# A graph layer with normalisation: x, b2 and d2 folded into the neighbours' sums, and every second product block of 20 steps split into f32r parts

### What does this kernel compute?

```python
def lap_mul(A, x):
    d = 1.0 / jnp.sqrt(jnp.sum(A, axis=-1))
    return d[:, None] * (A @ (d[:, None] * x))

z = leaky_relu(lap_mul(adj, x) @ W1 + b1, 0.1)
sq = jnp.sum(z * z, axis=-1)
d2 = jnp.maximum(sq[:, None] + sq[None, :] - 2.0 * (z @ z.T), 0.0)
S = jnp.exp(-jnp.sqrt(d2 + 1e-10) / 2)
S = jnp.where(ranks_of_row(S) < 4, S, 0.0)      # the four largest of each row
out = layernorm(x + lap_mul(S + adj, x) @ W2 + b2)
```

### What does the change do?

`SLOTS_TAIL` goes from 4 to 5 and `in_parts` now holds for the odd blocks of steps 36 to 55 too. For these ScalarE makes the high part and VectorE the low part, of the block and of the rows of `ycur`. x is loaded into `gsum` in four transfers when the scores are done, each sum begins by adding b2 to it, the weights are multiplied by d2, and `norm` is one multiply-add by d2 that reads the product from PSUM. The loops of the last part are unrolled.

```diff
--- before.py
+++ after.py
@@ -100,7 +100,8 @@
     STEPS = NG * GT
     HEAD = HEAD_STEPS * STEP_BLOCKS
     BLOCKS = STEPS * STEP_BLOCKS
-    SLOTS_TAIL = 4
+    SLOTS_TAIL = 5
+    PARTS_END = (NG - 1) * GT * STEP_BLOCKS
 
     order = list(range(NG - EARLY, NG)) + list(range(NG - EARLY))
     early_tiles = range((NG - EARLY) * GT, NT)
@@ -123,7 +124,7 @@
         return next(e for e in range(FIRST_SCAN, SCANS) if units_by(2 * e + 1) > unit)
 
     def in_parts(n):
-        return n < HEAD and n % BPG == BPG - 1
+        return n < PARTS_END and n % BPG == BPG - 1
 
     table_at = {}
     for e in range(FIRST_SCAN, SCANS):
...
@@ -318,6 +323,12 @@
         s23 = maker(both)
         lent = ExitStack()
         ring2 = maker(lent)("ring2", [P, R2, WB])
+        lent.close()
+        lent = ExitStack()
+        sl = maker(lent)
+        t_high = sl("t_high", [P, 2, WB], F32R)
+        ty_high = sl("ty_high", [P, 2, TPB, D], F32R)
+        ty_low = sl("ty_low", [P, 2, TPB, D], F32R)
         lent.close()
         ring_low = s23("ring_low", [P, R2, WB], F32R)
         cand = s23("cand", [P, EARLY * GT, NQ * TOP])
@@ -354,20 +365,21 @@
         sr = maker(right)
         gsum = y1
 
-        a_tail = sr("a_tail", [P, SLOTS_TAIL, WB], F32, "right")
+        lent = ExitStack()
+        a_tail = maker(lent)("a_tail", [P, SLOTS_TAIL, WB], F32, "right")
+        lent.close()
+        tail_low = sr("tail_low", [P, SLOTS_TAIL, WB], F32R, "right")
         rows4 = sr("rows4", [P, 2, 4 * KNN, D], F32, "right")
         xt_last = sr("xt_last", [P, GT * P], F32, "right")
         ofin = sr("ofin", [P, 2, IBS, BLK], F32, "right")
         b2b = sr("b2b", [P, D], F32, "right")
         s_c = sr("s_c", [P, 2, 4 * KNN], F32, "right")
-        d2_f = sr("d2_f", [P, GT], F32, "right")
         stats = sr("stats", [P, GT, 6], F32, "right")
         mv = sr("mv", [P, GT, 2], F32, "right")
         sd = sr("sd", [P, GT], F32, "right")
         rstd = sr("rstd", [P, GT], F32, "right")
         eps_c = sr("eps_c", [P, 1], F32, "right")
 
-        xb = sr("xb", [P, 2, GT, D], F32, "right")
         res = sr("res", [P, GT, D], F32, "right")
         y_out = sr("y_out", [P, 2, GT, D], F32, "right")
         right.close()
@@ -699,6 +711,13 @@
             act.dma_start(xt_last[:], xT[:, order[NG - 1] * GT * P:(order[NG - 1] + 1) * GT * P]).then_inc(xt_last_loaded, 16)
             exp_group(NG - 1)
 
+            act.dma_start(b2b[:], b2.partition_broadcast(P)).then_inc(b2_loaded, 16)
+            act.wait_ge(quarter_free, SCANS)
+            act.wait_ge(prod_ready, HEAD // BPG + IBS)
+            for k in range(NQ):
+                tiles = slice(k * NT // NQ, (k + 1) * NT // NQ)
+                act.dma_start(gsum[:, k * QW:(k + 1) * QW].rearrange("p (t f) -> p t f", f=D), x_t[:, tiles, :]
+                              ).then_inc(gx_loaded[k], 16)
 
             def scaled_tail(p):
                 act.wait_ge(xg_loaded[p % 2], 16 * (p // 2 + 1))
@@ -709,31 +728,41 @@
                                          scale=d2_all[:, t:t + 1])
                 ins.then_inc(ycur_tail, 1)
 
-            scaled_tail(NG - 2)
-            scaled_tail(NG - 1)
-
-            def norm_load(q, par):
-                act.dma_start(xb[:, par], x_t[:, ds(q * GT, GT), :]).then_inc(xb_loaded[par], 16)
+            first_p = HEAD_STEPS // GT
+            def high_rows(p):
+                if p < NG - 2:
+                    act.wait_ge(ycur_ready, p + 1)
+                else:
+                    act.wait_ge(ycur_tail, p - (NG - 2) + 1)
+                act.activation(ty_high[:, p % 2], ycur[:, p % 2, TPB:, :], ACT.Copy).then_inc(yhigh_tail, 1)
+
+            def high_block(n):
+                c = n // BPG
+                slot, landed, count = a_slot(n)
+                if c - HEAD // BPG >= 2:
+                    act.wait_ge(prod_ready, c - 1 + IBS)
+                act.wait_ge(landed, count)
+                act.activation(t_high[:, c % 2], slot, ACT.Copy).then_inc(thigh_ready, 1)
+
+            act.wait_ge(prod_ready, HEAD // BPG + IBS)
+            for p in range(first_p, NG - 2):
+                high_rows(p)
+            for n in range(HEAD, PARTS_END):
+                if n == (NG - 3) * GT * STEP_BLOCKS + 16:
+                    scaled_tail(NG - 2)
+                    high_rows(NG - 2)
+                if n == (NG - 2) * GT * STEP_BLOCKS + 16:
+                    scaled_tail(NG - 1)
+                if in_parts(n):
+                    high_block(n)
 
             act.wait_ge(pool_consts, CONSTS + 1)
 
-            def finish(q, par, more):
+            for q in range(GT):
                 act.wait_ge(var_ready, q + 1)
                 act.activation(sd[:], mv[:, :, 1], ACT.Sqrt, bias=eps_c[:]).then_inc(sd_ready, 1)
                 act.wait_ge(y_ready, q + 1)
-                act.dma_start(out_t[:, ds(q * GT, GT), :], y_out[:, par]).then_inc(y_stored[par], 16)
-                if more:
-                    norm_load(q + 2, par)
-
-            act.dma_start(b2b[:], b2.partition_broadcast(P)).then_inc(b2_loaded, 16)
-            norm_load(0, 0)
-            norm_load(1, 1)
-            with act.Fori(0, (GT - 2) // 2) as half_q:
-                q = half_q * 2
-                finish(q, 0, True)
-                finish(q + 1, 1, True)
-            finish(GT - 2, 0, False)
-            finish(GT - 1, 1, False)
+                act.dma_start(out_t[:, q * GT:(q + 1) * GT, :], y_out[:, q % 2]).then_inc(y_stored[q % 2], 16)
             for par in range(2):
                 act.wait_ge(y_stored[par], 16 * (GT // 2 + 1))
 
@@ -864,16 +893,23 @@
                 k = b * TPB + jt
                 acols = slice(jt * BLK, (jt + 1) * BLK)
                 if in_parts(n):
-                    if jt == 0:
-                        pe.wait_ge(yparts, 2 * (g + 1))
-                    if jt % 2 == 0:
-                        pe.wait_ge(alow_ready, 2 * (n // BPG) + jt // 2 + 1)
-                    yh, yl = yhigh[:, g % 2, jt, :], ylow[:, g % 2, jt, :]
-                    ah, al = ahigh[:, acols], ring_low[:, n % R2, acols]
+                    if n < HEAD:
+                        if jt == 0:
+                            pe.wait_ge(yparts, 2 * (g + 1))
+                        if jt % 2 == 0:
+                            pe.wait_ge(alow_ready, 2 * (n // BPG) + jt // 2 + 1)
+                        yh, yl = yhigh[:, g % 2, jt, :], ylow[:, g % 2, jt, :]
+                        ah, al = ahigh[:, acols], ring_low[:, n % R2, acols]
+                    else:
+                        if jt == 0:
+                            pe.wait_ge(ylow_tail, g - HEAD_STEPS // GT + 1)
+                            pe.wait_ge(tlow_ready, (n - HEAD) // BPG + 1)
+                        yh, yl = ty_high[:, g % 2, jt, :], ty_low[:, g % 2, jt, :]
+                        ah, al = t_high[:, n // BPG % 2, acols], tail_low[:, (n - HEAD) % SLOTS_TAIL, acols]
                     pe.matmul(pp[:, par, c, :], yh, ah, start=False, stop=False)
                     pe.matmul(pp[:, par, c, :], yl, ah, start=False, stop=False)
                     mm = pe.matmul(pp[:, par, c, :], yh, al, start=False, stop=(k == GT - 1))
-                    if jt == 1:
+                    if jt == 1 and n < HEAD:
                         mm.then_inc(ahalf_used, 1)
                 else:
                     mm = pe.matmul(pp[:, par, c, :], ycur[:, g % 2, k, :], a[:, acols],
@@ -1145,30 +1181,57 @@
 
             def sum_neighbours(s, par):
 
-                dve.tensor_copy(s_c[:, par, :], s_all[:, ds(s * (4 * KNN), 4 * KNN)]).then_inc(scal_ready, 1)
+                tiles = [P, 4, KNN]
+                dve.tensor_tensor(s_c[:, par, :].rearrange("p (t k) -> p t k", k=KNN),
+                                  s_all[:, s * 4 * KNN:(s + 1) * 4 * KNN].rearrange("p (t k) -> p t k", k=KNN),
+                                  d2_all[:, 4 * s:4 * s + 4].unsqueeze(2).to_broadcast(tiles), ALU.mult
+                                  ).then_inc(scal_ready, 1)
+                if s == 0:
+                    dve.wait_ge(b2_loaded, 16)
+                dve.wait_ge(gx_loaded[s // 4], 16)
+                four = gsum[:, s * 4 * D:(s + 1) * 4 * D].rearrange("p (t f) -> p t f", f=D)
+                dve.tensor_tensor(four, four, b2b[:].unsqueeze(1).to_broadcast([P, 4, D]), ALU.add).then_inc(gs_step, 1)
                 dve.wait_ge(scal_ready, s + 1)
                 dve.wait_ge(gathered[par], (s - par) * (4 * KNN * 8) + 16 * 4 * KNN)
                 for k in range(KNN):
-                    if k:
-                        dve.wait_ge(gs_step, s * 3 + k)
+                    dve.wait_ge(gs_step, s * 4 + k + 1)
                     for i in range(4):
-                        to = gsum[:, ds(s * (4 * D) + i * D, D)]
+                        to = gsum[:, (4 * s + i) * D:(4 * s + i + 1) * D]
                         j = i * KNN + k
-                        if k == 0:
```

(67 more changed lines are left out.)

### What does the profiler show before the change?

How to read it: one execution, slowest core, us unless ns; L and a number is a source line. 1 busy time by engine, 2 the same in 40 slices (tenths; PEclk the granted TensorE clock), 3 DMA queues, 4 the chain that set the end, 5 groups by cost and what they waited for, 6 DMA issues and landing times.

```text
span 2811.7 us, 23542 instructions
## 1 busy us (share of the span) xinstructions
PE 2565.3 (91%) x8068; PEld 1497.8 (53%) x8068; DVE 2106.7 (75%) x2280; ACT 1144.7 (41%) x1259; POOL 838.7 (30%) x654
## 2 busy tenths in 40 slices
PE   0457989999999999996999999999999999999997
PEld 0123434444445655554677776777777676444443
DVE  5888877666534867558999999999999998223277
ACT  0000000000003655447877888787888876000000
POOL 0000000000000000000555555555554553677750
PEclk9779999999999999999999999999999999999998
DMA  9999988776636444541344443444444444999996
GB/s 370 395 393 412 388 345 327 286 326 275 285 143 224 150 180 180 209 172 60 105 165 165 150 168 139 172 150 157 157 156 166 150 152 172 360 359 367 360 332 200
DMA packets 123173, 662.40 MB, mean 236 GB/s; under 512 B 14256, under 2 KB 39344, under 8 KB 47536
## 3 DMA queue, kind: packets, MB, share of 16 engines
q1 hardware_dynamic: 95776, 627.28, 58.8%
q0 software_dynamic: 10352, 24.66, 2.8%
q10 hardware_dynamic: 16928, 8.98, 1.1%
HBM read 652.48 MB, written 8.39 MB: 235 GB/s over the span
## 4 chain that ended last, share of the span: by engine, by line
PE 52%; issue 33%; DVE 6%; POOL 5%; ACT 3%; DMA 0%; POOLq 0%; DVEq 0%; ACTq 0%
PE pp L879 14%; PE pp L820 9%; PE gb L806 7%; PE gb L808 7%; PE gb L807 7%; POOL rows L602 5%; DVE cand L1077 2%; DVE cand_at L1089 2%; PE pp L874 2%; PE pp L875 2%; PE pp L873 2%; ACT y L665 1%; ACT aggT L665 1%; ACT gb L657 1%; PE gb L764 0%
## 5 line engine op out<-in xcount | busy, mean ns | idle before, releaser
L957 DVE TENSOR_TENSOR acc<-acc,ring 128x2048 f32<-128x2048 f32 x202 | 463.1, 2293 | 154.8 <-DMA ring<-adjb 152.4
L1077 DVE MAX8 cand<-y 128x8 f32<-128x2048 f32 x224 | 511.2, 2282 | 81.3 <-ACT y L665 80.8
L665 ACT ACTIVATE y<-gb 128x1024 f32<-128x1024 f32 x448 | 458.6, 1024 | 270.4 <-PE gb L808 238.6
L657 ACT ACTIVATE gb<-sqb 128x1024 f32<-128x1024 f32 x512 | 526.8, 1029 | 16.5 <-PE gb L835 0.3
L806 PE MATMUL gb<-zTh 128*128 128x512 f32 x1024 | 496.4, 485 | 31.6 <-ACT gb L657 31.6
L1089 DVE FIND_INDEX8 cand_at<-cand,y 128x8 uint32<-128x2048 f32 x224 | 511.7, 2284 | 0.3 <-issue 0.3
L808 PE MATMUL gb<-zTh,zTl 128*128 128x512 f32 x1024 | 405.9, 396 | 0.0
L807 PE MATMUL gb<-zTl,zTh 128*128 128x512 f32 x1024 | 404.0, 395 | 0.0
L879 PE MATMUL pp<-a_tail,ycur 128*128 128x512 f32 x896 | 388.2, 594 | 0.1
L764 PE MATMUL gb<-ring,y 128*128 128x512 f32 x704 | 329.0, 623 | 51.3 <-ACT d_all L622 27.4
L563 POOL TENSOR_TENSOR ring_low<-ring,ahigh 128x1024 fp32r<-128x1024 f32 x144 | 345.1, 2396 | 11.6
(11 more groups left out here) (118 smaller groups left out, 2027.4 us busy)
## 6 DMA issues: line engine op xcount, KB each, us to landing
ring<-adjb SPq DMA_DIRECT2D x452, 1024.0 KB, 5.2
a_tail<-adjb SPq DMA_DIRECT2D x112, 1024.0 KB, 7.2
aggT<-adjb SPq DMA_DIRECT2D x26, 1024.0 KB, 12.8
ycur<-x SPq DMA_DIRECT2D x8, 512.0 KB, 6.3
yw_table<-xw_g POOLq DMA_DIRECT2D x8, 512.0 KB, 4.0
rows<-yw_table,nb_all POOLq DMA_INDIRECT x256, 5.3
xb<-x ACTq DMA_DIRECT2D x8, 512.0 KB, 17.7
out<-y_out ACTq DMA_DIRECT2D x8, 512.0 KB, 5.6
```

Of the source, the lines that this page charges most:

```text
L657: act.activation(gb[:, 2 * h:2 * h + 2, :].rearrange("p a b -> p (a b)"), sqb[:, cols], ACT.Copy).then_inc(seeded, 1)
L665: act.activation(keys_of(e)[:, h * HW:(h + 1) * HW], gb[:, 2 * h:2 * h + 2, :].rearrange("p a b -> p (a b)"), ACT.Copy).then_inc(half_read ...
L957: dve.tensor_tensor(acc[:], slots1[before] if k == 1 else acc[:], slots1[slot], ALU.add).then_inc(rows_added, 1)
L1077: dve.max(best, keys_of(e)).then_inc(knn_step, 1)
```

### How long did it take before?

| | before |
|---|---|
| time, median of 3 runs (lowest, highest) | 2813.99 us (2806.91, 2819.2) |
| profiled execution: its own time, its span | 2813.47 us, 2811.7 us |
| TensorE matmul busy (share of the span) | 2565.3 us (91%) |
| VectorE busy | 2106.7 us (75%) |
| ScalarE busy | 1144.7 us (41%) |
| GpSimd busy | 838.7 us (30%) |
| granted TensorE clock, mean | 0.971 |
| HBM read, mean rate | 652.48 MB, 235 GB/s |

### What was expected?

The prediction took GpSimd's gathers to set the end already. From 2814 us it took 10 for VectorE's lateness, 8 for normalisations and 1 for the last product, and added 4 for loads and clock: 2799 us, range 2788 to 2818.

### Did it help?

The edit cost 2.1% of the run time.

The changed kernel takes 2876.68 us (median of 4 runs, 2870.86 to 2877.13); the kernel before took 2814.47 us in the same runs. The ratio is 1.021, with a 95% interval of 1.0188 to 1.0231: slower by 62 us.

The account below looks back on a forecast made before the run.

Parts of the forecast that it names:

- The gathers already set the end, and nearly nothing of TensorE's 27 us reaches it: TensorE's 20 steps: 160 f32r matmuls save 0.17 us each, 27 us, of which nearly nothing reaches the end directly.
- VectorE waits for gathers: VectorE's sums, one per 1.5 steps: 19 us of steps against 20 us of gathers, so VectorE waits, and TensorE for it.
- Sixteen sums of 16 gathers at 1.25 us make 320 us, also after the change: GpSimd's 256 gathers from 2389.6 to 2729.7 us: 0.944 us each plus a gap of about 0.3, making 320 us.
- The strongest way to a slower kernel: fuller queues lengthen each gather by 0.1 us, 2825 us: GpSimd's 256 gathers, each 0.1 us longer through fuller queues, end at about 2825 us; chance of a slower kernel 0.1.
- VectorE no longer comes late to the gathers, which gives back at most 9.9 us: The gathers' stretch: GpSimd's waiting for VectorE goes away, at most 9.9 us; the sum counts 10 us.
- The normalisations and the last product give back 8 + 1 us: Behind the last gather: three normalisations, each about 2.6 us shorter, save 8 us; a shorter wait before the last product 1.
- The loads of x and a lower clock cost 4 us: 4 MB of x load while the gathers' table is stored, and idling TensorE may get a lower clock: 4 us lost.

### Why was the prediction wrong?

The main cause, shown: VectorE's 40 new subtractions of 128x2048 (2.29 us each) read two SBUF operands and hold up the gathers that GpSimd issues beside them, and from 2489 us on the gathers set the end. The mean gather went from 954 to 1186 ns, 256 x 232 ns = 59 us, and the kernel became 62 us slower. With these subtractions alone added to the kernel before, it took 2871.35 us, against 2818.13 beside it, and the mean gather 1202 ns; with one operand of each moved to PSUM it took 2814.86 us and 956 ns. With them taken out of the changed kernel (ScalarE writes a plain copy in their place) it took 2823.86 us and 961 ns.

So both ways the subtractions are worth about 53 us of the 62. They lengthen the gathers by some 59 us, but part of that fills time in which GpSimd would have waited for VectorE: 24.1 us without the subtractions, 10.9 with them. The other 9 us are the balance of smaller parts, told below; no run separates them all.

- *The gathers already set the end, and nearly nothing of TensorE's 27 us reaches it.* Right in effect: without the subtractions, but with all the faster matmuls, the kernel took 2823.86 us; with x, b2 and d2 folded in and no split behind the scores it took 2814.15 us. But the kernel before was nearly level. From 2385 us on TensorE waited only 10.8 us, and GpSimd only 9.9 us for VectorE, and the chain that ended last ran through the products up to 2533 us and only then through the gathers.
- *VectorE waits for gathers.* Right in kind: it waited 73.6 us for them in the changed kernel, and 8.6 before.
- *Sixteen sums of 16 gathers at 1.25 us make 320 us, also after the change.* This is the step that failed. The prediction took GpSimd's 0.944 us per gather as a constant and VectorE's new 92 us as free, since VectorE had idle time. It never asked what the new VectorE instruction shares with the engine that sets the end. A gather took 1.186 us on the mean, with its gap of 0.3 us 1.49, so the term was 380 us; the whole stretch of gathers was 400.4 us instead of 340.1.
- *The strongest way to a slower kernel: fuller queues lengthen each gather by 0.1 us, 2825 us.* The right term with a wrong cause and less than half of its size (232 ns on the mean). The changed kernel's queues were no fuller than before (362 and 355 GB/s from 2450 to 2550 us, against 361 and 352), and with fuller ones (387 GB/s) and no subtractions a gather took 0.96 us.
- *VectorE no longer comes late to the gathers, which gives back at most 9.9 us.* Missed: GpSimd waited 10.9 us for it in the changed kernel, and 24.1 us without the subtractions. The first sum stands behind the first products in VectorE's order, and TensorE waited 18.5 us there while ScalarE issued the four loads of x (6.88, 7.66 and 3.13 us for three of them) ahead of the first high part. With the loads and no split behind the scores GpSimd waited 8.7 us. That the late first split block makes the difference is argued and not shown.
- *The normalisations and the last product give back 8 + 1 us.* Right: with x, b2 and d2 folded in and no split behind the scores, the time from the last gather to the end fell by 10.1 us. The product behind the last normalisation fell from 3.78 to 2.05 us, as its wait fell from 3.81 to 1.20 us. In the changed kernel that time fell by 12.1 us, but there it measures something else: its last gather was not on the chain that ended last, which left the gathers at the fifteenth sum.
- *The loads of x and a lower clock cost 4 us.* From the table's store to the first gather there were 10.8 to 11.6 us in the four kernels that load x early, and 5.1, 7.4 and 7.9 in three that don't: the loads cost 3 to 6 us. The granted clock did fall (0.88 to 0.95 from 2500 to 2800 us), but that this cost nothing, because TensorE waited for VectorE anyway, is argued and not shown.

The Trainium skill's page "SBUF — State Buffer", section "Who interferes with whom", states that a VectorE instruction with two SBUF inputs contends with a GpSimd instruction that reads SBUF, and one with at most one SBUF input outside the two-port modes doesn't. The runs agree: an indirect gather, which takes its row numbers from SBUF, took 1.9 to 3.0 us beside the first kind and as a rule 0.94 beside the second. The same section takes `tensor_tensor` as one that didn't stall GpSimd's DMA issue, and infers that descriptors need only the write interface; for these indirect gathers the measurement differs, and it decides.

The 8.6 us by which the scores ended later in the changed kernel's profile stay open. Its table's store came at 2393.0 us; with the same code up to there it came at 2382.8, 2384.9 and 2392.4 us in three other kernels' profiles.

### What carries over to other kernels?

Before work is moved to an engine with idle time, ask what it shares with the engine that sets the end: here a two-operand SBUF instruction on VectorE cost a GpSimd gather 1.5 us each time, though neither waits for the other by a semaphore. Work that must run beside GpSimd's indirect transfers is better given one SBUF operand (the other in PSUM), or, where ScalarE can do it, put there (40 more copies of 128x2048 on ScalarE left the mean gather at 961 ns); cutting each subtraction in four gave back only half of what the gathers had lost. And when gathers set the end, a faster TensorE is worth nothing until they are fewer, or start sooner.

### What did the runs show of the hardware?

- A gather started beside a VectorE subtraction of 2.29 us with two SBUF operands ends about 0.8 us after the subtraction, however far into it it began (2.75 us long when it started 0.35 us behind, 2.50 when 0.61; the same for all 39 long gathers of the changed kernel, started 0.07 to 1.3 us behind). The subtraction is not slowed: 2.29 us on the mean beside the gathers, 2.28 with one operand in PSUM. This blocking shows as busy time of the gather (1186 ns mean), not as a wait, and no releaser is named for it; only the maximum beside the median (3027 against 944 ns) and the timeline tell it.
- With the subtraction cut into four of 128x512 without a gap, the gathers that were held up for long (12) ended 0.8 us after the last of the four, and others got through in 1.15 to 1.45 us. What decides between the two is open.
- The same instruction with one operand in PSUM took the same time (2281 against 2288 ns) and blocked no gather.
- Issuing four 1 MB loads one behind the other on ScalarE's queue took it 0.85, 6.88, 7.66 and 3.13 us; from 2388.6 to 2407.2 us it computed nothing.
